# Second tile's first exponential and transposes ahead of the first tile's values, with moved copies, products and a bias addition, in a fused attention and MLP kernel

## The edit

The page's line numbers are those of the kernel before. On ScalarE, the factor that scales the first tile's hidden layer back (`deq`) is now computed by two small activations ahead of `round_x(0)`; VectorE did it in one operation. On TensorE, the transpose of the first quantised tile stands ahead of the key projection and two warming products are gone. The four products `mix_down_near` stand one place later each, the last one behind `project_q(1)`. `keep_x2(1)`, the addition of the bias row to x2, stands ahead of `normalise2(1)`. The exponential of tile 1, half 0, stands ahead of the second copy of tile 0; the transposes of that half ahead of `values(0)`; of the copies of tile 1, half 0 goes to VectorE and half 1 to ScalarE. At the end, `down_low(1)` stands ahead of `transpose_xm(0)`, the copy of `w_dn` ahead of that of `xm_t`, the parts of the down projection are interleaved in another order, and tile 1 has a bank for each of its four hidden chunks, each announced by itself. GpSimd's last `tree_down` stands ahead of the folding of the up matrix.

```diff
--- before.py
+++ after.py
@@ -139,6 +139,7 @@
         xm = sb("xm", [P, TILES, D])
         xm_t = sb("xm_t", [P, TILES, P])
         gt = sb("gt", [P, TILES, NC, P])
+        rw = sb("rw", [P, 1])
         scratch = sb("scratch", [P, 2])
         warm = sb("warm", [P, 1], BF16)
 
@@ -156,11 +157,11 @@
 
         w_sum, w_tot, w_mean, w_scale, w_round, w_clip, w_int, w_ok1, w_ok2 = (
             sem(f"w_{n}") for n in ("sum", "tot", "mean", "scale", "round", "clip", "int", "ok1", "ok2"))
-        t_xc, t_am, t_st, t_r, t_xq, t_deq, t_tr, t_xt, t_h, t_gl = (
-            sem(f"t_{n}") for n in ("xc", "am", "st", "r", "xq", "deq", "tr", "xt", "h", "gl"))
+        t_xc, t_am, t_st, t_r, t_xq, t_rw, t_tr, t_xt, t_h, t_gl = (
+            sem(f"t_{n}") for n in ("xc", "am", "st", "r", "xq", "rw", "tr", "xt", "h", "gl"))
         t_gam, t_gst, t_gr, t_gdeq, t_gtr, t_y = (
             sem(f"t_{n}") for n in ("gam", "gst", "gr", "gdeq", "gtr", "y"))
-        t_gq, t_gt = ([sem(f"t_{n}{t}") for t in range(TILES)] for n in ("gq", "gt"))
+        t_gq, t_gt, t_deq = ([sem(f"t_{n}{t}") for t in range(TILES)] for n in ("gq", "gt", "deq"))
 
         a_kp, a_ke, a_vp, a_vz, a_xn, a_tr, a_xt, a_q, a_qt, a_bias, a_row = (
             sem(f"a_{n}") for n in ("kp", "ke", "vp", "vz", "xn", "tr", "xt", "q", "qt", "bias", "row"))
@@ -210,7 +211,8 @@
         dn_low = bank[2]
         up_turned = bank[3]
         xm_turned = [bank[7], bank[7]]
-        up_hid = [[bank[6], bank[3]], [bank[0], bank[1]]]
+        up_hid = [[bank[b][:, a:a + P] for b, a in ((6, 0), (6, P), (3, 0), (3, P))], [bank[b][:, 0:P] for b in (0, 1, 2, 7)]]
+        hid_done = [(2, 2, 4, 4), (5, 6, 7, 8)]
 
         def pairs(ap):
             return ap.rearrange("p (k j) -> p k j", j=2)
@@ -409,11 +411,11 @@
                 tree_down(s)
             reciprocal_std(2, 1)
             tree_down(5)
+            tree_down(6)
             scale_up(0)
             add_up()
             scale_up(1)
             sum_up()
-            tree_down(6)
             reciprocal_std(3, 0)
             reciprocal_std(3, 1)
 
@@ -501,8 +503,17 @@
             def gelu(t):
 
                 act.wait_ge(t_h, t + 1)
-                act.wait_ge(t_deq, t + 1)
+                act.wait_ge(t_deq[t], 1)
                 nc.scalar.activation(gl[t], hid[t], ACT.Gelu, scale=deq[:, 0, t:t + 1]).then_inc(t_gl, 1)
+
+            def dequantise_x0():
+
+                act.wait_ge(rstd_ok[1], 1)
+                act.wait_ge(w_mean, 1)
+                nc.scalar.activation(rw[:], rstd[:, 1, 0:1], ACT.Copy, scale=wmean[:, 0:1]).then_inc(t_rw, 1)
+                act.wait_ge(t_rw, 1)
+                act.wait_ge(t_st, 1)
+                nc.scalar.activation(deq[:, 0, 0:1], qstep[:, 0, 0:1], ACT.Copy, scale=rw[:]).then_inc(t_deq[0], 1)
 
             def quantise_g1():
 
@@ -566,13 +577,10 @@
 
             def gelu_up(t):
 
+                act.wait_ge(f_bias, 1)
                 for c in range(NC):
-                    if c % 2 == 0:
-                        act.wait_ge(m_h, 2 * t + c // 2 + 1)
-                    if c == 0:
-                        act.wait_ge(f_bias, 1)
-                    nc.scalar.activation(gt[:, t, c, :], up_hid[t][c // 2][:, c % 2 * P:(c % 2 + 1) * P],
-                                         ACT.Gelu, bias=b_up[:, c:c + 1]).then_inc(m_g, 1)
+                    act.wait_ge(m_h, hid_done[t][c])
+                    nc.scalar.activation(gt[:, t, c, :], up_hid[t][c], ACT.Gelu, bias=b_up[:, c:c + 1]).then_inc(m_g, 1)
 
             act.wait_ge(scratch_ok, 1)
             load_table(ACT.Gelu)
@@ -588,6 +596,7 @@
             round_w(1)
             cast_w2()
             cast_w1()
+            dequantise_x0()
             round_x(0)
             copy_x1(0)
             gelu(0)
@@ -616,15 +625,15 @@
             evacuate_dnrows()
             softmax_exp(0, 1)
             evacuate_pt(0, 0)
+            softmax_exp(1, 0)
             evacuate_pt(0, 1)
-            softmax_exp(1, 0)
             softmax_exp(1, 1)
-            evacuate_pt(1, 0)
+            evacuate_pt(1, 1)
 
             load_table(ACT.Gelu)
             evacuate_wup()
+            evacuate_wdn()
             evacuate_xm0()
-            evacuate_wdn()
             gelu_up(0)
             gelu_up(1)
 
@@ -726,13 +735,12 @@
                 dve.wait_ge(t_r, t + 1)
                 nc.vector.tensor_scalar(xq[:, t], xc[t], qscale[:, 0, t:t + 1], MAGIC, ALU.mult, ALU.add).then_inc(t_xq, 1)
 
-            def dequantise_x(t):
-
-                one = slice(t, t + 1)
-                dve.wait_ge(rstd_ok[1], t + 1)
+            def dequantise_x1():
+
+                dve.wait_ge(rstd_ok[1], 2)
                 dve.wait_ge(w_mean, 1)
-                nc.vector.tensor_scalar(deq[:, 0, one], qstep[:, 0, one], rstd[:, 1, one], wmean[:, 0:1], ALU.mult,
-                                        ALU.mult).then_inc(t_deq, 1)
+                nc.vector.tensor_scalar(deq[:, 0, 1:2], qstep[:, 0, 1:2], rstd[:, 1, 1:2], wmean[:, 0:1], ALU.mult,
+                                        ALU.mult).then_inc(t_deq[1], 1)
 
             def measure_g(t):
 
@@ -824,7 +832,7 @@
 
             def keep_x2(t):
 
-                dve.wait_ge(a_xn, t + 1)
+                dve.wait_ge(x_ok[2], t + 1)
                 dve.wait_ge(a_row, 1)
                 nc.vector.tensor_tensor(x2[:, t], x2_sum[t], bias[:, 0], ALU.add).then_inc(x2_copied, 1)
 
@@ -864,12 +872,11 @@
             statistics(1, 1)
             centre_x(1)
             guard_variance(1, 1)
-            dequantise_x(0)
             measure_x(1)
             step_x(1)
             quantise_x(1)
             measure_g(0)
-            dequantise_x(1)
+            dequantise_x1()
             step_g(0)
             quantise_g0(0)
             quantise_g0(1)
@@ -888,15 +895,15 @@
             statistics(2, 1)
             guard_variance(2, 1)
             keep_x2(0)
+            keep_x2(1)
             normalise2(1)
             subtract_max(0, 0)
             subtract_max(0, 1)
-            keep_x2(1)
             subtract_max(1, 0)
             subtract_max(1, 1)
+            evacuate_pt(1, 0)
             invert_weights(0)
             divide_values(0)
-            evacuate_pt(1, 1)
             raw_statistics(3, 0)
             statistics(3, 0)
             guard_variance(3, 0)
@@ -1007,6 +1014,7 @@
                 pe.wait_ge(a_xn, t + 1)
                 if t:
                     pe.wait_ge(x2_copied, 1)
+                    pe.wait_ge(a_xn, 1)
                 else:
                     pe.wait_ge(t_gt[1], 1)
                 nc.tensor.transpose(stage[t][:, 0:P], xn[:, t], ident[:]).then_inc(a_tr, 1)
@@ -1148,11 +1156,9 @@
                 if t:
                     pe.wait_ge(a_rd, 2)
                     pe.wait_ge(a_ot, 2)
+                    pe.wait_ge(f_wdn, 1)
                 for c in range(NC):
-                    last = nc.tensor.matmul(up_hid[t][c // 2][:, c % 2 * P:(c % 2 + 1) * P], w_up[:, c], xm_t[:, t],
-                                            start=True, stop=True)
-                    if c % 2:
-                        last.then_inc(m_h, 1)
+                    nc.tensor.matmul(up_hid[t][c], w_up[:, c], xm_t[:, t], start=True, stop=True).then_inc(m_h, 1)
 
             def down_mlp(t, chunks):
 
@@ -1180,9 +1186,8 @@
             states(1, 1)
             sum_dims(1, 0, HALF)
             sum_dims(1, HALF, HD)
+            transpose_xq(0)
             project_k()
-            transpose_xq(0)
-            keep_warm(0, 2)
             hidden(0)
             sum_bias()
             transpose_xq(1)
@@ -1196,38 +1201,38 @@
             transpose_gq(1, 0)
             transpose_gq(1, 1)
             up_low(1)
-            mix_down_near(0)
             ternary_out(1)
             transpose_xn(0)
+            mix_down_near(0)
+            project_q(0)
             mix_down_near(1)
-            project_q(0)
-            mix_down_near(2)
             scores(0, 0)
             scores(0, 1)
             transpose_xn(1)
+            mix_down_near(2)
+            project_q(1)
             mix_down_near(3)
-            project_q(1)
             scores(1, 0)
             transpose_p(0, 0)
             scores(1, 1)
             transpose_p(0, 1)
             residual_o(0)
             residual_o(1)
+            transpose_p(1, 0)
             values(0)
-            transpose_p(1, 0)
             transpose_p(1, 1)
             project_o(0)
             values(1)
             transpose_up()
             down_low(0)
             project_o(1)
+            down_low(1)
             transpose_xm(0)
-            down_low(1)
             up_mlp(0)
+            down_mlp(0, (0, 1))
             transpose_xm(1)
-            down_mlp(0, (0, 1))
+            down_mlp(0, (2, 3))
             up_mlp(1)
-            down_mlp(0, (2, 3))
             down_mlp(1, range(NC))
```

## What the kernel has to compute

```python
x1 = x + retention(norm(x), ctx, ctx)              # 16 heads of 8, rotary, decay mask
x2 = x1 + bitlinear(gelu(bitlinear(norm(x1), w1)), w2)   # activations to 8 bits, weights ternary
n  = norm(x2)                                      # mean and variance over 128 features
q, k, v = n @ Wq.T + bq, ctx @ Wk.T + bk, ctx @ Wv.T + bv   # 16 heads of 8
p  = softmax(q @ k.T / sqrt(8))
x3 = x2 + (p @ v) @ Wo.T + bo
h  = gelu(butterfly(norm(x3) @ W_exp + b_exp, up_weights) + up_bias)     # 512 wide
out = x3 + butterfly(h, down_weights) @ W_con + b_con + down_bias
```

## Where the time went without the edit

| quantity | value |
|---|---|
| time, median of 3 runs (lowest to highest) | 44.6 us (44.51 to 44.75) |
| time of the profiled execution | 44.69 us |
| its span on the slowest core, and on all 8 | 42.7 us; 41.9 to 42.7 us |
| TensorE busy | 37.6 us (88%) |
| VectorE busy | 29.3 us (69%) |
| ScalarE busy | 27.9 us (65%) |
| GpSimd busy | 28.9 us (68%) |
| granted TensorE clock | 1.0 on every core |

### Its profile

One profiled execution on the slowest core, in us unless ns is written; L12 is line 12 of the kernel. 1 busy time (PEld: TensorE's weight loads), 2 busy tenths in 40 slices (PEclk: granted clock), 3 DMA queues, 4 the chain that ended last, 5 costly groups with the idle time before them and its releaser, 6 DMA issues.

```text
span 42.7 us, 1016 instructions; the slowest of 8 cores (41.9 to 42.7 us)
## 1 busy us (share of the span) xinstructions
PE 37.6 (88%) x335; PEld 26.6 (62%) x335; DVE 29.3 (69%) x86; ACT 27.9 (65%) x67; POOL 28.9 (68%) x50
## 2 busy tenths in 40 slices
PE   0999899999999999979999995998996999799800
PEld 0331585379778764646997573547974989589600
DVE  0000997999689899997879499999879886340410
ACT  2910596394299479988999936979759356928200
POOL 4960898898992998899984999999997501300000
PEclk9999999999999999999999999999999999999999
DMA  0297889899988960000000000000000000000021
GB/s 0 23 308 86 81 167 303 249 314 356 292 282 253 342 245 31 0 0 0 23 0 0 0 8 0 0 8 0 15 0 0 0 0 0 0 0 0 0 74 48
DMA packets 1883, 3.74 MB, mean 88 GB/s; under 512 B 211, under 2 KB 982, under 8 KB 1878
## 3 DMA queue, kind: packets, MB, share of 16 engines
q1 hardware_dynamic: 1878, 3.69, 31.0%
HBM read 3.55 MB, written 0.13 MB: 86 GB/s over the span
## 4 chain that ended last, share of the span: by engine, by line
PE 60%; DVE 11%; ACT 10%; DMA 8%; issue 4%; SPq 1%
PE psum L943 9%; PE psum L928 8%; DMA x_pack_s<-all_dram 8%; PE psum L1031 5%; PE psum L1046 5%; PE psum L1163 4%; PE psum L1152 4%; PE psum L1059 3%; DVE amax L740 3%; ACT L484 3%; PE psum L936 3%; PE psum L1088 2%; PE psum L1017 2%; ACT ke L451 2%; PE psum L1122 2%
## 5 line engine op out<-in xcount | busy, mean ns | idle before, releaser
L307 POOL TENSOR_TENSOR rstd<-veps,neg_half 128x1 f32<-128x1 f32 x8 | 4.4, 555 | 3.7 <-DVE veps L684 3.3
L921 PE MATMUL psum<-warm 128*128 128x512 bf16 (+1 forms) x15 | 5.6, 522 | 1.0 <-DVE warm L633 1.0
L943 PEld LDWEIGHTS psum<-pr,dg 128*128 128x128 f32 x32 | 4.0, 191 | 1.1 <-issue 0.6
L484 ACT ACT_TABLE_LOAD x3 | 3.8, 1283 | 0.8 <-PEq L1329 0.8
L943 PE MATMUL psum<-pr,dg 128*128 128x128 f32 x32 | 4.1, 278 | 0.0
L928 PE MATMUL psum<-kv,prefix 128*128 128x512 f32 x8 | 3.9, 612 | 0.0
L921 PEld LDWEIGHTS psum<-warm 128*128 128x128 bf16 x15 | 1.9, 136 | 2.8 <-issue 1.6
L326 POOL TENSOR_TENSOR gup<-tree_pack_s,gup 128x32 f32<-128x32 f32 (+4 forms) x5 | 2.9, 571 | 0.4
L663 DVE TENSOR_TENSOR pr<-psum,q 128x512 f32<-128x512 f32 x4 | 2.8, 692 | 0.3 <-PE psum L928 0.2
L574 ACT ACTIVATE gt<-psum,b_up 128x128 f32<-128x128 f32 x8 | 2.3, 371 | 1.0 <-PE psum L1152 1.0
L341 POOL TENSOR_TENSOR gdn<-tree_pack_s,gdn 128x32 f32<-128x32 f32 (+4 forms) x5 | 2.8, 550 | 0.2
(11 more groups left out here) (136 smaller groups left out, 99.9 us busy)
## 6 DMA issues: line engine op xcount, KB each, us to landing
tree_pack_s<-all_dram SPq DMA_DIRECT2D x1, 1016.0 KB, 9.6
w_pack_s<-all_dram SPq DMA_DIRECT2D x2, 256.0 KB, 6.1
diag_pack_s<-all_dram SPq DMA_DIRECT2D x1, 512.0 KB, 10.3
up_pack_s<-all_dram SPq DMA_DIRECT2D x1, 268.0 KB, 9.9
dn_pack_s<-all_dram SPq DMA_DIRECT2D x1, 260.0 KB, 6.7
k_pack_s<-all_dram SPq DMA_DIRECT2D x1, 256.0 KB, 3.4
ctx_pack_s<-all_dram SPq DMA_DIRECT2D x1, 196.0 KB, 6.9
attn_pack_s<-all_dram SPq DMA_DIRECT2D x1, 193.0 KB, 7.2
```

The source lines that it names most:

```text
L307: nc.gpsimd.tensor_tensor(rstd[:, n, one], veps[:, n, one], neg_half[:, one], ALU.pow).then_inc(rstd_ok[n], 1)
L484: nc.scalar.activation(scratch[:, 1:2], scratch[:, 0:1], function)
L921: nc.tensor.matmul(bank[b][:, 0:columns], warm[:].broadcast_to([P, P]), warm[:].broadcast_to([P, columns]), start=True, stop=True)
L943: last = nc.tensor.matmul(retained[t][:, 0:D], dg[:, t], pr0[:, t, d], start=False, stop=(d == HD - 1))
```

## Timing with the edit

The edit cost 4.2% of the run time.

| quantity | before | after |
|---|---|---|
| median of 7 runs each | 44.51 us | 46.59 us |
| ratio, after to before | | 1.042 (95% interval 1.038 to 1.046) |
| time of the profiled execution | 44.69 us | 46.63 us |
| its span on the slowest core | 42.7 us (core 5) | 44.9 us (core 3) |

The ratio leaves out the slow executions, two of the changed kernel's seven (one had a clock of 0.85 on four cores), while the medians hold all.

The account below looks back on a forecast made before the run. From 22 us TensorE carries most of the chain, waiting for single copies of ScalarE and VectorE, so engine order decides. Terms -0.15 + 0.25 + 0.55 = +0.65 us, less 0.25, took 44.6 to 45.0 us, range 44.4 to 45.4.

Parts of the forecast that it names:

- Ternary stage: Ternary stage: VectorE loses the 0.27 us `deq` and the first tile's transpose moves ahead of the key projection; 0.15 us gained.
- Attention: Attention: one exponential and the other tile's transposes delay the first values about 0.4 us; 0.25 us lost at second output projection.
- the late first output projection: Attention: first output projection, late by about 0.4 us, holds up the second values and the statistics ahead of the second reciprocal.
- Ahead of the MLP: Second output projection to first up product: projection, four down products and two copies in one line, 1.8 us, so 0.8 lost.
- Behind it: Behind the first up product: TensorE's 0.25 us idle ahead of the second transpose disappears, filled by down products.
- The 0.25 us taken off the sum: Whole kernel: 0.25 us taken off the +0.65 us sum because small waits absorb each other.

## Afterwards

### Why the prediction was wrong

The kernel was forecast at 45.0 us, between 44.4 and 45.4. It takes 46.59 us against 44.51 us. The direction was right; the size, and several of the steps, were not.

**The main cause, which no term of the forecast held.** Behind the last addition the forecast let everything stay as it was; it put the end of the last store at no change and gave no reason. In the kernel before, the last store lands 1.6 us after its issue on every core. In the changed kernel it lands in 3.0 to 3.3 us on four of eight cores, and the slowest core sets the time: about 1.5 us of the 2.2 us by which the profiled spans differ (42.7 and 44.9 us). The last addition accounts for the other 0.7 us. What holds the store up is a load of 16,384 bytes of instructions, which the old kernel does not make. Of the store's 128 packets of 512 bytes, 120 are done before the load ends and exactly 8 behind it (on the slowest core by 42.63 us and from 43.38 us on, the load's end). On the cores whose load happens to run near 39 us, ahead of the last store, the store lands in 1.6 us. Of the eleven kernels that were run, the four with the old order in the attention had two such loads, and the seven with the new order had the third on all eight cores. With only the exchange in the attention put into the old kernel (the second tile's first exponential and transposes ahead of the first tile's values, its two copies swapped between ScalarE and VectorE), the load appeared on all cores and the kernel became 3.3% slower, although its last addition moved by 0.07 us. With only the changed end put in, there was no load, every store landed in 1.6 us, and the kernel was 2.0% slower. With everything but the changed end, the last addition came 0.24 us earlier than before, and the kernel was 4.6% slower.

In all traces together, 45 cores had the load begin behind the issue of the last store. On every one of them exactly 8 packets ended behind the load (the first of them 0.02 to 0.06 us behind it), 15 of the store's 16 completion signals came 1.5 to 1.7 us after the issue, as in the old kernel, and only the sixteenth came after 2.6 to 4.1 us. So one sixteenth of the store waits for the load. That this sixteenth is the share of one DMA engine, and that this engine carried the load, is inferred; the records do not name the engine. Why the exchange makes the load appear is open, and that no other part of the change would bring it too is not shown, as the changed kernel was not run with the old order in the attention. It is not the length of a program: with TensorE's program as long as the old one, or ScalarE's and VectorE's, the load stayed; with ScalarE's program lengthened or TensorE's shortened to that of the changed kernel, the old kernel had none; and the exchange alone brought it with every engine's number of instructions as in the old kernel. It is not the distance of the two stores: with them 0.89 us apart again, as in the old kernel, and not 2.20, the load stayed.

The Trainium skill, "Runtime: NRT & Kernel Launch", section "Instruction fetch mechanics", says that an engine's instruction memory is refilled in blocks of 16 KiB by a DMA queue of the sequencer's own, and that such a crossing is mostly hidden. The size agrees with the records here, and what the loads near 20 and 30 us cost was not measured; they met no store. For the third the measurement decides: it cost about 1.5 us, since a store that the whole kernel waits for met it.

**The computation itself, step by step.** The last addition came later by 0.70 us (median over the cores, from the second tile's statistics behind retention), where the sum of the forecast's terms was 0.65 us. That these agree is luck: against the forecast the attention came out 0.37 us better and the part behind the first up product 0.39 us worse.

- Ternary stage, 0.15 us to be gained from the moved scale factor: right in kind, 0.10 us measured (2.03 to 1.93 us). With the factor on VectorE again it went back to 2.03. The two warming products that were left out, to which the forecast gave no term, matter as well: put back into the changed kernel they cost 0.21 us (1.93 to 2.14), though leaving them out of the old kernel gained nothing.
- Attention, first values 0.4 us later and the second output projection 0.25 us later: the first half held (0.28 us, 13.24 to 13.52), the second failed in sign. The second values started 0.14 us earlier (16.26 to 16.12) and the second output projection 0.12 us earlier (18.37 to 18.25). The step that failed was that the late first output projection would hold them up. It was late by about as much as forecast (0.35 us, 15.35 to 15.70 from the first maximum over the hidden layer), but in the old kernel the second values had stood 0.90 us behind it, waiting for VectorE's copy of tile 1 (on the slowest core it ended at 32.54 us and they started at 32.65). With the copies exchanged they follow it after 0.42 us, so 0.48 us of waiting took the delay up. The exchange alone, in the old kernel, left the second values 0.06 us later and the second output projection 0.07 us later. The rest, about 0.2 us gained, comes from other parts of the change and was not taken apart.
- Ahead of the MLP, 1.8 us from the second output projection to the first up product instead of 1.0: right. It was 1.79 us against 1.02, and 1.01 with both old orders put back. Four products (0.45 us) stood ahead of the transpose, and the copy of `w_dn` (0.60 us) ahead of the short copy for which TensorE waited; how the 0.78 us are shared between the two was not measured.
- Behind it, 0.25 us of idle time to be won by a better order of up and down products: wrong, 0.14 us was lost (4.66 to 4.80). The idle time ahead of the second transpose did go, but TensorE now idles ahead of the down products instead, which wait for the first GELU, and the second tile's transpose stands behind four of them. Its operand was ready 0.58 us after the first up product (1.35 before), yet it started after 1.84 us (1.41 before), so that the second tile's up products came 0.38 us later (2.12 to 2.50 us). From there to the last addition 0.23 us was won back (2.54 to 2.31), as fewer down products were left. No run put this transpose alone back; with the whole end put back, all these stretches were the old ones again. With the last half of the first tile's down products put behind the second tile's up products again, in the changed kernel, that gain was lost (5.03 us in all).
- The 0.25 us taken off the sum because small waits absorb each other: no run shows such a term. The one wait that absorbed a delay is that of the second values, already counted above, and 0.70 us came out.

So without the 0.25 us taken off, the sum would have said 45.25 us, by luck of two errors that cancel; it is the load that takes the time to 46.6 us.

### What to carry to other kernels

What the next product waits for, a transpose and its short copy, goes ahead of work that is needed later, even when that is ready first; this was worth 0.78 us of 44.5 here, found by exchanging two lines on each of two engines. Products that wait for a result should not be queued ahead of a transpose whose operand is ready: that moved the second tile's up products 0.38 us. When the cores of one program fall into two groups of spans at the same clock, compare the waits behind the last instruction and the number of instruction loads in the list of queues before looking at the schedule: an order that is 0.24 us better in computation was 4.6% slower that way. Compare where the stages begin as well, since in one execution of a kernel without the third load a core took 44.6 us because its early stages ran about 2 us late. And a term is needed for what happens behind the last instruction, because the store is as late as its last sixteenth: 15 of its 16 completion signals came on time.

### What the runs showed of the hardware that was not expected

- One instruction load of 16,384 bytes took 0.88 to 2.03 us in the DMA records of these kernels, while 120 of a store's 128 packets of 512 bytes were done within about 1.2 us of the issue. When the load began behind the store's issue, the other 8 packets ended only behind the load, and the landing went from 1.6 to between 2.6 and 4.1 us.
- The third load appeared or not with the order of work in the middle of the kernel, some 10 us ahead of it, in programs of unchanged length. It was there on all eight cores or on none. When it was there, it began either between 38.0 and 40.6 us, 0.6 to 2.1 us ahead of the issue of the last store (11 cores), or 0.6 to 1.5 us behind it (45 cores), and which of the two differed between cores that run the same program. In the first case the last store landed in 1.5 to 1.6 us on nine of the cores and in 2.0 and 2.3 us on the two whose load began within 0.9 us ahead of it.
